# Scattering the experts' results straight to token order, and moving the shared expert's up-projections and a mask inside an attention and expert-layer kernel

### Which function is being tuned?

```python
xn = _layernorm(x, axis=-1)
x = x + attention(xn) + ffn(xn)

# attention: 16 heads of 16, q and k with rotary embedding
scores = jnp.einsum('bshd,bthd->bhst', q, k) / jnp.sqrt(jnp.asarray(D, x.dtype))
scores = jnp.where(causal[None, None], -jnp.inf, scores)
attn = jax.nn.softmax(scores, axis=-1)
out = jnp.einsum('bhst,bthd->bshd', attn, v).reshape(B, S, E) @ Wo + bo

# ffn: E = 8, K = 2, INTER = 176
scores = jnp.sqrt(jax.nn.softplus(xt @ gate_w.T))
_, idx = jax.lax.top_k(scores + gate_b, K)
cw = jnp.einsum('tk,tke->te', jnp.take_along_axis(scores, idx, axis=1), jax.nn.one_hot(idx, E))
for e in range(E):
    y = y + _expert(xt, w1[e], w2[e], w3[e], cw[:, e])      # (silu(x w1) * (x w3)) w2
return y + _expert(xt, sw1, sw2, sw3)
```

### What was edited?

Three things change. First, the results' way back: the slot-to-token index is inverted on the chip. VectorE writes one-hot tiles (`places`, `marks`) in units 12 to 14, TensorE multiplies them in 16 small matmuls in unit 15, and VectorE turns the product into a row number for each slot. Each routed block's result is then scattered by GpSimd to its token's row (23 indirect DMAs, each as its pair is ready; the ring of three results stays), the 16 gathers are gone, and the rows are read with 4 plain DMAs of 512 KB once all are written. Second, the shared expert's up-projections, their tanh and gating move from behind the routed pairs into attention units 12 to 15, one pair of tiles in each, where no row maxima are left to do; the products wait in a buffer of their own (`h_sh`). Third, in these four units the causal mask is added to the scores by a matmul for each head instead of GpSimd's select. The norms for the scales move from unit 14 to 11.

```diff
@@ -40,8 +40,9 @@
 SCALE_EXP = 196
 SPARE = SEQ + P
 RANK_AT = 6
-NORM_AT = 14
-SQUARES_AT = 2
+NORM_AT = 11
+SQUARES_AT = 1
+FILL_AT = 12
 NORM2 = float(DIM)
...
         w_turned = att[:, :, 0:P].rearrange("p (k m e) c -> p k m e c", k=KT2, m=2)
         scratch = nc.dram_tensor("scratch", (BATCH, 2, 2 * P, SEQ), F32)
         xs = nc.dram_tensor("xs", (SLOTS, DIM), F32)
...
+        words = WORK // 2 + CWC * DIM
+        hp = work[0:HR, words:words + 8 * P].bitcast(FP16).rearrange("p (r m k n t) -> p r m k n t", r=2, m=2, k=2, n=2)
+        y_s = p_t[:, 2, :, :].rearrange("p i t -> p (i t)")[:, 0:YS * 2 * DIM].rearrange("p (r n d) -> p r n d", r=YS, n=2)
+        back = p_t[:, 0:2, :, :].rearrange("p n i t -> p (n i t)").rearrange("p (m d) -> p m d", d=DIM)
...
@@ -368,25 +393,19 @@
                 sp.dma_start(xs_s[:, n % XS, 0:nb, :],
                              xs[2 * n * P:(2 * n + nb) * P, :].rearrange("(n p) d -> p n d", p=P)).then_inc(xs_in[n % XS], 16)
 
-            def ys_store(n):
-
-                nb = min(2, BLOCKS - 2 * n)
-                sp.wait_ge(ys_read, n + 1)
-                sp.dma_start(ys[2 * n * P:(2 * n + nb) * P, :].rearrange("(n p) d -> p n d", p=P),
-                             y_s[:, n % YS, 0:nb, :]).then_inc(ys_out[n % YS], 16)
-
             sp.wait_ge(scattered, 16 * 2 * TILES)
             for e in range(2):
                 sp.wait_ge(turned_out[e], 16 * BATCH)
             for n in range(XS):
                 xs_load(n)
-            for n in range(PAIRS):
-                if n + XS < PAIRS:
-                    xs_load(n + XS)
-                if n >= 3:
-                    ys_store(n - 3)
-            for n in range(PAIRS - 3, PAIRS):
-                ys_store(n)
+            for n in range(XS, PAIRS):
+                xs_load(n)
+            sp.wait_ge(pv_ready, UNITS_A)
+            for n in range(YS):
+                sp.wait_ge(ys_out[n], 16 * sum(min(2, BLOCKS - 2 * m) for m in range(n, PAIRS, YS)))
+            for f in range(TILES // 2):
+                sp.dma_start(back[:, 4 * f:4 * (f + 1), :],
+                             yt[SLOTS:, :].rearrange("(p m) d -> p m d", p=P)[:, 4 * f:4 * (f + 1)]).then_inc(back_in[f], 16)
             for f in range(TILES // 2):
                 sp.wait_ge(combined, f + 1)
...
@@ -481,16 +501,21 @@
                 pool.indirect_dma_start(xs[:, :], bass.IndirectOffsetOnAxis(ap=dest[:, pick * TILES + t:pick * TILES + t + 1], axis=0),
                                         xn[:, t, :], None).then_inc(scattered, 16)
 
-            def gather(n):
-
-                t, pick = divmod(n, 2)
-                pool.indirect_dma_start(back[pick][:, t, :], None, ys[:, :],
-                                        bass.IndirectOffsetOnAxis(ap=dest[:, pick * TILES + t:pick * TILES + t + 1], axis=0)
-                                        ).then_inc(gathered[t], 16)
+            def results(n):
+
+                for i in range(min(2, BLOCKS - 2 * n)):
+                    pool.indirect_dma_start(yt[:, :], bass.IndirectOffsetOnAxis(ap=token_row[:, 2 * n + i:2 * n + i + 1], axis=0),
+                                            y_s[:, n % YS, i, :], None).then_inc(ys_out[n % YS], 16)
 
             pool.affine_select(out=tri[:, :], in_=ones[:, :], compare_op=ALU.is_ge, fill=0.0, base=-1,
                                pattern=[[1, P]], channel_multiplier=-1).then_inc(tri_set, 1)
             pool.iota(numbers[:, :], pattern=[[1, NUMBERS]], base=0, channel_multiplier=0,
...
                         scatter(n)
                     sent += 2
             assert sent >= 2 * TILES
-            for n in range(YS):
-                pool.wait_ge(ys_out[n], 16 * len(range(n, PAIRS, YS)))
-            pool.wait_ge(pv_ready, UNITS_A)
-            for n in range(2 * TILES):
-                gather(n)
+            pool.wait_ge(inverse_done, 1)
+            for n in range(PAIRS):
+                pool.wait_ge(ys_read, n + 1)
+                results(n)
 
         @block.scalar
         def _(act):
...
+            def tanh_shared(n):
+
+                act.wait_ge(up_sh, n + 1)
+                if n >= 2:
+                    act.wait_ge(s1_sh, n - 1)
+                act.activation(th[:, n % 2, :, :], ps[:, 0:2, 0:INTER], ACT.Tanh, scale=0.5 / XSCALE).then_inc(th_sh, 1)
+
             for u in range(UNITS_A):
+                if u >= FILL_AT:
+                    tanh_shared(u - FILL_AT)
                 softmax(u, 0)
                 if u + 2 < UNITS_A:
                     top_turned(u + 2)
...
@@ -897,6 +933,38 @@
                     step(dve.tensor_tensor(weighed[:, n * TILES:(n + 1) * TILES, :], gt[:, 14 + n], gt[:, 13], ALU.mult))
                 step(dve.tensor_reduce(cw[:, :], weighed[:, :, :], AX.X, ALU.add))
 
+            def marks_of():
+
+                dve.wait_ge(dest_done, 1)
+                wide = [P, 2 * TILES, NUMBERS]
+                step(dve.tensor_scalar(slots_i[:, 0, :], dest[:, :], 7, None, ALU.logical_shift_right))
+                step(dve.tensor_scalar(slots_i[:, 1, :], dest[:, :], P - 1, None, ALU.bitwise_and))
+                step(dve.tensor_copy(slots_f[:, :, :], slots_i[:, :, :]))
+                step(dve.tensor_tensor(in_block[:, :, :], slots_f[:, 0, :].unsqueeze(2).to_broadcast(wide),
+                                       numbers[:, :].unsqueeze(1).to_broadcast(wide), ALU.is_equal))
+                for n in range(2):
+                    m = slice(n * TILES, (n + 1) * TILES)
+                    dve.tensor_tensor(marks[:, m, 0, :], in_block[:, m, :],
+                                      columns[:, 1:2 * TILES + 1].rearrange("p (t n) -> p n t", n=2)[:, n].unsqueeze(2).to_broadcast(
+                                          [P, TILES, NUMBERS]), ALU.mult).then_inc(marks_done, 1)
+                dve.tensor_scalar(marks[:, :, 1, :], in_block[:, :, :], row_ids[:, :], None, ALU.mult).then_inc(marks_done, 1)
+
+            def places_of(lo, hi):
+
+                for m in range(lo, hi):
+                    dve.tensor_scalar(places[:, m, :], columns[:, :], slots_f[:, 1, m:m + 1], None, ALU.is_equal).then_inc(marks_done, 1)
+
+            def inverse():
+
+                dve.wait_ge(inverse_ready, 1)
+                dve.tensor_copy(origin[:, 0:2, :], ps[:, 2, SPARE:SPARE + 2 * NUMBERS].rearrange("p (n b) -> p n b", n=2)).then_inc(inverse_read, 1)
+                dve.wait_ge(inverse_read, 1)
+                step(dve.scalar_tensor_tensor(origin[:, 2, :], origin[:, 0, :], 0.0, slot_ids[:, :], ALU.is_equal, ALU.mult))
+                step(dve.scalar_tensor_tensor(origin[:, 3, :], origin[:, 1, :], float(2 * TILES), origin[:, 0, :], ALU.mult, ALU.add))
+                step(dve.tensor_scalar(origin[:, 1, :], origin[:, 0, :], 0.0, float(SLOTS - 1), ALU.is_gt, ALU.mult))
+                step(dve.tensor_tensor(origin[:, 3, :], origin[:, 3, :], origin[:, 2, :], ALU.add))
+                dve.tensor_tensor(token_row[:, :], origin[:, 3, :], origin[:, 1, :], ALU.add).then_inc(inverse_done, 1)
+
             def attended(u, o):
...
@@ -912,9 +980,21 @@
                 dve.tensor_copy(att_t[:, :, b * SEQ + s * P:b * SEQ + (s + 1) * P], ps[:, 2:4, SPARE:]).then_inc(at_done, 1)
 
 
+            def gated_shared(n):
+
+                dve.wait_ge(th_sh, n + 1)
+                dve.scalar_tensor_tensor(s1[:, n % 2, :, :], th[:, n % 2, :, :], 1.0, ps[:, 0:2, 0:INTER],
+                                         ALU.add, ALU.mult).then_inc(s1_sh, 1)
+                dve.wait_ge(s1_sh, n + 1)
+                dve.scalar_tensor_tensor(h_sh[:, n, :, :], s1[:, n % 2, :, :], bound[:, 2, EXPERTS:CWC],
+                                         ps[:, 0:2, INTER:UPC], ALU.mult, ALU.mult).then_inc(s2_sh, 1)
+
             for u in range(UNITS_A):
                 if u + AHEAD < UNITS_A:
                     row_max(u + AHEAD, 0)
+                if u >= FILL_AT:
+                    dve.wait_ge(scales_set, 2)
+                    gated_shared(u - FILL_AT)
                 if u >= BACK:
                     attended(u - BACK, ps[:, 0:2, SPARE:].rearrange("p s (h d) -> p s h d", d=STRIP))
                 if u + AHEAD < UNITS_A:
...
                     combine_weights()
+                if u == 12:
+                    marks_of()
+                if u == 13:
+                    places_of(0, TILES)
+                if u == 14:
+                    places_of(TILES, 2 * TILES)
+                if u == 15:
+                    inverse()
 
             def x_low(w):
 
...
@@ -995,11 +1079,11 @@
             def combine(f):
 
                 dve.wait_ge(y_done, f + 1)
+                dve.wait_ge(back_in[f], 16)
                 for t in (2 * f, 2 * f + 1):
-                    dve.wait_ge(gathered[t], 16 * 2)
                     for n in range(2):
                         c = n * TILES + t
-                        ins = dve.scalar_tensor_tensor(xin[:, t, :], back[n][:, t, :], cw[:, c:c + 1], xin[:, t, :],
```

(113 more changed lines are left out.)

1 line of the change is left out of this document (added).

### What did one profiled run look like?

How to read it: one execution, slowest core, us unless ns; L and a number is a source line. 1 busy time by engine, 2 the same in 40 slices (tenths; PEclk the granted TensorE clock), 3 DMA queues, 4 the chain that set the end, 5 groups by cost and what they waited for, 6 DMA issues and landing times.

```text
span 189.6 us, 4411 instructions
## 1 busy us (share of the span) xinstructions
PE 163.3 (86%) x1585; PEld 118.2 (62%) x1585; DVE 126.6 (67%) x332; ACT 90.4 (48%) x184; POOL 83.8 (44%) x140
## 2 busy tenths in 40 slices
PE   7889999799999979899996997499999989999000
PEld 2458888454667656576674674378888867787000
DVE  1878897798766897967632522457888875656552
ACT  6694220330458876667754342247767756230000
POOL 6433735791286223788888840000000000377750
PEclk9999999999999999999998556969999999999855
DMA  4991376965007774054275125323562233133652
GB/s 114 380 350 35 122 117 153 175 110 122 2 5 113 245 243 158 6 155 141 69 181 152 57 104 178 107 59 112 168 194 82 89 111 111 53 97 103 205 157 80
DMA packets 22335, 24.72 MB, mean 130 GB/s; under 512 B 3131, under 2 KB 20395, under 8 KB 22187
## 3 DMA queue, kind: packets, MB, share of 16 engines
q1 hardware_dynamic: 19803, 20.08, 38.0%
q0 software_dynamic: 1536, 4.20, 7.1%
q10 hardware_dynamic: 976, 0.17, 0.5%
HBM read 13.04 MB, written 12.12 MB: 133 GB/s over the span
## 4 chain that ended last, share of the span: by engine, by line
PE 65%; DVE 11%; POOL 8%; DMA 7%; issue 5%; ACT 1%; POOLq 1%; SPq 0%; ACTq 0%
PE ps L1113 10%; PE ps L1234 9%; PE ps L1067 7%; POOL p_t L487 7%; PE ps L1185 6%; PE ps L1123 5%; PE ps L1275 5%; PE ps L1077 4%; PE ps L1100 4%; DMA qk<-top_c 3%; PE ps L1248 3%; PE ps L1212 3%; PE ps L1192 3%; PE ps L1141 2%; PE ps L1134 2%
## 5 line engine op out<-in xcount | busy, mean ns | idle before, releaser
L487 POOL DMA_INDIRECT p_t<-ys,dest x16 | 15.3, 957 | 55.3 <-DMA ys<-p_t 50.7
L594 ACT ACTIVATE p_t<-ps 128x768 f32<-128x768 f32 x32 | 25.8, 807 | 24.3 <-PE ps L1123 24.3
L1123 PE MATMUL ps<-qk 32*128 32x256 f32 (+1 forms) x256 | 31.7, 368 | 0.0
L1113 PE MATMUL ps<-qk 32*128 32x128 f32 (+1 forms) x256 | 29.6, 348 | 0.0
L445 POOL TENSOR_SCALAR_AFFINE_SELECT p_t<-p_t 128x512 f32<-128x512 f32 x32 | 20.1, 643 | 19.3 <-ACT p_t L594 19.1
L1123 PEld LDWEIGHTS ps<-qk 32*128 32x128 f32 x256 | 23.3, 197 | 3.4 <-issue 2.1
L768 DVE TENSOR_REDUCE top<-ps 128x2 f32<-128x512 f32 x32 | 21.7, 680 | 0.0
L767 DVE TENSOR_REDUCE top<-ps 128x2 f32<-128x256 f32 x32 | 13.5, 422 | 11.9 <-PE ps L1113 11.5
L1113 PEld LDWEIGHTS ps<-qk 32*128 32x128 f32 x256 | 16.7, 185 | 6.8 <-issue 6.8
L1234 PE MATMUL ps<-w,parts_s 128*128 x92 | 16.5, 324 | 1.4 <-DVE parts_s L953 1.4
L481 POOL DMA_INDIRECT xs<-xn,dest x16 | 15.8, 988 | 3.8 <-issue 3.8
(11 more groups left out here) (155 smaller groups left out, 303.7 us busy)
## 6 DMA issues: line engine op xcount, KB each, us to landing
work<-xs SPq DMA_DIRECT2D x11, 256.0 KB, 2.9
ys<-p_t SPq DMA_DIRECT2D x11, 256.0 KB, 2.1
xs<-zero SPq DMA_DIRECT2D x3, 768.0 KB, 4.4
scratch<-work SPq DMA_DIRECT2D x8, 256.0 KB, 4.8
qk<-scratch SPq DMA_DIRECT2D x16, 128.0 KB, 4.3
w<-in_w SPq DMA_DIRECT2D x1, 1584.0 KB, 9.4
out<-xin SPq DMA_DIRECT2D x4, 256.0 KB, 2.6
flat<-in_w SPq DMA_DIRECT2D x1, 832.0 KB
```

The lines of the kernel that those rows point to most:

```text
L487: pool.indirect_dma_start(back[pick][:, t, :], None, ys[:, :], bass.IndirectOffsetOnAxis(ap=dest[:, pick * TILES + t:pick * TILES + t + 1] ...
L594: act.activation(p_t[:, u % RING, i:i + 2, 0:SPARE], ps[:, 4 + i:6 + i, 0:SPARE], ACT.Exp, scale=HD ** -0.5).then_inc(exp_done, 1)
L1113: mm = pe.matmul(ps[:, i, s * P:s * P + (s + 1) * P], qk[r, b, 0, g, s * P:(s + 1) * P], qk[r, b, 1, g, 0:(s + 1) * P], start=False, stop= ...
L1123: mm = pe.matmul(ps[:, 4 + i, s * SEQ:s * SEQ + (2 - s) * P], qk[r, b, 1, g, s * P:(s + 1) * P], qk[r, b, 0, g, s * P:], start=(s == 0), s ...
```

### How fast was the old version?

| | before |
|---|---|
| time, median of 3 (lowest to highest) | 190.18 us (188.8 to 201.09) |
| the profiled execution: its own time, its span | 191.32 us, 189.6 us |
| TensorE busy | 163.3 us (86%) |
| VectorE busy | 126.6 us (67%) |
| ScalarE busy | 90.4 us (48%) |
| GpSimd busy | 83.8 us (44%) |
| token rows gathered (L487), 16 indirect DMAs | 957 ns each on GpSimd |
| weighted adds (L1002), 16 | 483 ns each on VectorE |
| output projection (L1264), 32 matmuls | 7.6 us busy |
| the chain that ended last | TensorE 65%, VectorE 11%, GpSimd 8%, DMA 7% |

### What happened to the run time?

The kernel now needs 3.4% less time.

The changed kernel takes 183.45 us (median of 4, 182.77 to 184.19) against 190.26 before: a ratio of 0.966, 95% interval 0.961 to 0.971. It is 6.8 us faster; 180.5 were forecast. Some executions of a kernel run at a lower clock and are some per cent longer, as the one of 201.09 us before, and the ratios leave them out. The profiled execution took 184.03 us with a span of 182.3, against a span of 189.6 before.

The account below looks back on a forecast made before the run. The prediction took the way back of the routed results, through GpSimd's gathers, to bound the end. Its sum was 190.2 - 11 for the tail + 1.5 for the extra attention work = 180.5 us, range 175 to 187.

Parts of the forecast that it names:

- the way back bound the kernel before: End of the kernel: GpSimd's gathers after the last store bind; some 23 us lie between that store and the last row.
- The extra work in the attention's end costs 1 to 2 us net: Units 12 to 15: 9 us added on TensorE at full clock, mostly repaid by a filled gap; net loss 1 to 2 us.
- The last routed result comes 3 to 5 us sooner: End of the routed pairs: with the shared up-projections removed, the last result comes 3 to 5 us sooner, at about 157.
- Scatter and loads overlap the shared pairs: Behind the last routed result: scatter about 4.2 us, then four plain loads of 8 to 10 us overlapping the shared downs.
- The shared pairs take 9 to 12 us and end at 168; the adds and the store take until 179: Tail: TensorE's shared downs take 9 to 12 us, ending about 168; four combines and the store end at about 179.
- The routed scatters fit beside TensorE: Routed pairs: scatters need 2.5 us of GpSimd per pair of blocks, beside about 3 us of TensorE.
- the tail's: Everything behind the routed pairs' start of change: the tail gives back 10 to 12 us, entered in the sum as 11.

### Why was the prediction right, and where its size was off?

The main cause of the gain, 190.26 to 183.45 us, is that the last results no longer pass through 16 gathers one behind the other. Before, GpSimd issued 16 gathers from 163.78 to 183.67 us, 1.25 us apart, and the last landed at 185.95; VectorE's weighted adds waited for them:

```profile
163.78 0.98 POOL L487 DMA_INDIRECT p_t<-ys,dest  x1 [50.68 <-DMA ys<-p_t]
...
182.72 0.95 POOL L487 DMA_INDIRECT p_t<-ys,dest  x1 [0.30 <-issue]
```

After, results are scattered as they come, and behind the last result the chain has no GpSimd and no DMA in it. That the way back bound the kernel before was said, and is shown by the change taken in halves. With the gathers kept and only the shared up-projections and the mask moved, the time did not move (ratio 0.9994, 0.995 to 1.004), though TensorE's last shared matmuls started 3.1 us sooner. With the scatter alone it fell by 1.4% (0.986, 0.978 to 0.994): in its trace the stretch behind the last result shrank from 28.4 to 22.9 us, but the attention's end came 3.2 us later. With both it fell by 3.4%: the stretch behind the last result is 21.3 us, and the attention's end only 1.3 us later, as TensorE kept its clock.

Step by step:

- *The extra work in the attention's end costs 1 to 2 us net.* Right: the first routed transpose came 1.28 us later, with 32 up matmuls, 16 masks and 16 short matmuls added. By the distances at which they start in the trace they are about 7.8 us of TensorE at full clock (4.8, 2.5 and 0.5), an estimate, where the forecast had 9. The forecast had said that the work would fill the 1.8 us gap before unit 14 and keep the clock at full. It did: before, TensorE was idle from 100 to 101.9 us and ran at 0.50, the 1.2 GHz level, from 103.1 to 116.5; after, it ran at 1.00, 2.4 GHz, from 99.3 to 117.8. With nothing but those up matmuls added to the kernel before, one traced execution kept the full clock and reached the routed pairs 1.7 us sooner than without them; two executions of the four of that kernel had a mean clock of 0.91 and took 198 us, so that it holds every time is not shown. With the scatter alone, where nothing fills, the clock was at half from 100 to 119 us in the traced execution. The Trainium skill, "TensorE: Matmul & The Clock Gate", section "Part 1: The HAM clock gate (the "warmup" mystery)", says that the throttled state is the default and that activity releases it. The traces agree only in part: with the filler the clock was 1.00, but without it TensorE is shown busy in all of the 19 us from 100 to 119 and stayed at 0.50, so being busy did not release it there.
- *The last routed result comes 3 to 5 us sooner.* This step failed: its copy ended at 161.01 instead of 161.19 us, only 1.5 us sooner counted from the first routed transpose. The forecast took the shared up-projections that had run in front of it as time won, at up to 0.3 us for each matmul. That is the length of one; they start 0.15 us apart, and the 16 in front of the last result took 2.4 us (two groups of 1.2). Of these, 1.3 were won: from the last routed up-projection, whose rows are below, to the result's copy it was 10.08 us before and is 8.76 now. For the last blocks' pace is set by the hand-over from TensorE to ScalarE to VectorE and back: in the 9.10 us from 152.0 TensorE is now busy 7.24 us, where in the 10.00 us from 151.0 it was busy 9.37 before. Part of the removed work had been hiding waits, and they came to light.
- *Scatter and loads overlap the shared pairs.* Right in what it costs, and in its size by luck: the loads were issued at 165.9 us, 4.9 us behind the last result for 4.2 said. The forecast added GpSimd's issue, 0.96 us, to the last gather's 3.23, which begins with that issue (182.72) and so holds it already; and it had no queue. GpSimd was two scatters behind and started the last at 163.42 for a result ready at 161.01; it landed 2.4 us behind that start. It cost nothing: with loads that waited for no scatter the time was 183.12 us, ratio 0.963 (0.955 to 0.971), for 0.966 (0.961 to 0.971). The four loads, for which the forecast gave 8 to 10 us without a row, took 9.2 us in the execution with nine adds left out (164.94 to 174.11).
- *The shared pairs take 9 to 12 us and end at 168; the adds and the store take until 179.* The length was right, 11.9 us from 161.6 to 173.5; the end was late because the start was. For adds and store the forecast left 11 us, and they took 8.8 (173.5 to 182.3). What it did not say is where the adds would stand: all 16 come behind the last but one shared pair on VectorE, with one add of the last pair's matmuls among them, 8.1 us from 171.55 to 179.68. They carry the end. Leaving 9 of them out brought the time to 180.68 us, 2.8 less.
- *The routed scatters fit beside TensorE.* Right: two issues take 2.5 us and a pair of blocks on TensorE 2.95, and ScalarE's copies of the results waited for TensorE alone.

The rows of the last routed up-projection, before and after:

```profile
151.11 1.21 PE ps L1234 x8
```

```profile
152.25 1.21 PE ps L1333 x8
```

So 180.5 us promised too much in one term, the tail's: it was to give back 11 us and gave 8.6 (1.5 and 7.1). The shortfall lies in the last routed result, said to come 4.2 us sooner and 1.5 sooner in fact; from there to the end the forecast had 22 us, and it took 21.3. With the sizes that the spans of the two traced executions show, the sum is 190.2 - 8.6 + 1.3 = 182.9, and 183.45 was measured.

### What carries over to other kernels?

When a serial way back and a compute tail end near each other, price both before and after the change: shortening the one that does not bind is worth little until the other is gone, here 0 and 1.4% apart and 3.4% together. Split such a comparison by stage, though: of the 5.2 us between the traces with the scatter alone and with both parts, 1.9 lie ahead of the routed pairs, where the clock stayed up, and not in the tail. Price a matmul by how far apart they start, 0.15 us here, and not by its length of 0.3. Work taken from a staggered pipeline's end is not all time won, as part of it covered hand-over waits; count what the busy share leaves. And read the program order of the cheap last engine: adds queued behind one late producer come back in full.

### What did the hardware show beside this?

Two steps of VectorE on 9 elements and one on 192, which set the scales in unit 11, took two to four times as long as the same steps in the kernel before. Instructions of VectorE in the kernel after (start, length, engine, line):

```profile
94.42 0.17 DVE L916 TENSOR_SCALAR bound<-bound 128x9 int32<-128x9 int32 x1
94.62 0.70 DVE L917 TENSOR_SCALAR bound<-bound 128x9 int32<-128x9 int32 x1
95.24 0.75 DVE L918 TENSOR_SCALAR bound<-bound 128x9 int32<-128x9 int32 x1
96.28 0.67 DVE L926 TENSOR_TENSOR owned<-owned,bound 128x192 f32<-128x192 f32 x1
```

and of GpSimd in the same stretch:

```profile
94.33 0.96 POOL L501 DMA_INDIRECT xs<-xn,dest  x1 [0.31 <-issue]
95.31 1.42 POOL L464 TENSOR_SCALAR_AFFINE_SELECT p_t<-p_t 128x512 f32<-128x512 f32 x2
```

In the kernel before the same two 9-element steps took 0.17 and 0.22 us and the product of 192 elements 0.36. The first slow step ends at 95.32, when the indirect DMA's issue ends at 95.29. The Trainium skill, "SBUF — State Buffer", section "Who interferes with whom", says that some forms of VectorE's instructions and GpSimd's share a pair of ports, and that whoever comes second blocks. The slow rows would fit that, but others do not: the first 9-element step, inside the same issue, took 0.17, and in the kernel before the steps of 0.22 and 0.36 us ran beside such an issue too:

```profile
104.06 0.98 POOL L481 DMA_INDIRECT xs<-xn,dest  x1 [0.17 <-issue]
```

```profile
104.55 0.36 DVE L890 TENSOR_TENSOR owned<-owned,bound 128x192 f32<-128x192 f32 x1
```

No run here took GpSimd's instruction away; the cause stays open. The delay stands ahead of a short wait of TensorE in front of unit 13, 0.76 us in the kernel after.
